# Second attention of a tower kernel: two heads at a time from 32-row strips of TensorE, keys masked by parity instead of by head

## The edit

The keys are masked by parity only (even or odd heads), for all heads at once: two instructions of 128x512 replace 16 of 128x256, in bf16 for the rough scores and in f32 for the scores. With the other parity at zero, a head is alone in a strip of 32 rows. Heads h and h+2 lie in neighbouring strips, and their products over 32 rows each are issued one after the other, t by t, into two banks. The shift is laid out so that each head's row lies in its own strip. DVE takes the largest of a pair in one reduction of 128x1024, where it took 128x512 per head. ACT keeps one exponential per head, and each releases its bank by itself. The f32 masks move from "att1" to the rough stage of "middle", behind its first two reductions. The order of work between the parts is kept: a pair takes four stretches where a head took two. Sizes of signals, tables and the small products follow.

```diff
@@ -54,6 +54,18 @@
 KC0 = [0, 86, 258]
 W2 = 471
 MASKED = -1e30
+
+
+PAIRS = [(4 * g + p, 4 * g + p + 2) for g in range(4) for p in range(2)]
+
+
+def place(h):
+
+    return h // 8, (h % 8) // 2, h % 2
+
+
+
+BY_ROW = [8 * c + 2 * r + p for r in range(4) for c in range(2) for p in range(2)]
 SLOPES = [float(np.float32(np.float32(2.0 ** (-8.0 / H)) ** np.float32(n + 1))) for n in range(H)]
 
 
...
@@ -298,16 +314,16 @@
         root32 = sb("root32", [32, T])
         root1 = sb("root1", [TT, 4, 3, 32])
         qr = sb("qr", [P, 4, T])
-        km = sb("km", [P, 4, 256])
+        km = sb("km", [P, 2, C, 256])
         q1b = qkb[:, 0:2, :]
-        kmb = qkb[:, 4:8, 0:256]
+        kmb = qkb[:, 4:8, 0:256].rearrange("p (e c) n -> p e c n", e=2)
         v1x = sb("v1x", [P, 2, H, 32])
         vlast = sb("vlast", [H, H, 32])
-        qlast = sb("qlast", [P, C, H])
+        qlast = sb("qlast", [P, C, 4, 32])
         klast = sb("klast", [P, C, H])
-        mlast = sb("mlast", [H, 1])
+        mlast = sb("mlast", [P, 1])
         mcol1 = sb("mcol1", [P, 2, H])
-        mtok1 = sb("mtok1", [P, 2, H])
+        mtok1 = sb("mtok1", [P, 2, 4, 32])
         shift1 = sb("shift1", [P, T], BF16)
         slast = sb("slast", [P, H], BF16)
         pklast = sb("pklast", [H, T])
...
@@ -920,7 +936,8 @@
                 pe.wait_ge(sin_done.sem, sin_done.at(i, 4))
                 pe.wait_ge(last_ready.sem, last_ready.at(i, 1))
                 for c in range(C):
-                    m = mm(PS[0:H, 4, 0:T], qlast[:, c, :], qr[:, 2 + c, :], c == 0, c == C - 1)
+                    m = mm(PS[:, 4, 0:T], qlast[:, c, :, :].rearrange("p r n -> p (r n)"), qr[:, 2 + c, :],
+                           c == 0, c == C - 1)
                 m.then_inc(rough_last.sem, 1)
                 for t in range(2):
                     for c in range(C):
...
@@ -930,32 +947,33 @@
                 yield
 
                 pe.wait_ge(q1b_ready.sem, q1b_ready.at(i, 1))
-                for h in range(H):
-                    if h >= 2:
-                        pe.wait_ge(rowmax1.sem, rowmax1.at(i, h - 1))
-                    else:
-                        pe.wait_ge(last_max.sem, last_max.at(i, h + 1))
-                    pe.wait_ge(kmb_ready.sem, kmb_ready.at(i, h + 1))
+                pe.wait_ge(last_max.sem, last_max.at(i, 2))
+                for n, pair in enumerate(PAIRS):
+                    pe.wait_ge(kmb_ready.sem, kmb_ready.at(i, n % 2 + 1))
+                    if n:
+                        pe.wait_ge(rowmax1.sem, rowmax1.at(i, n))
                     for t in range(2):
-                        m = mm(PS[:, 4 + h % 2, 256 * t:256 * t + 256], q1b[:, h // 8, t * P:(t + 1) * P],
-                               kmb[:, h % 4, :])
+                        for x, h in enumerate(pair):
+                            c, r, e = place(h)
+                            strip = slice(32 * r, 32 * r + 32)
+                            m = mm(PS[:, 4 + x, 256 * t:256 * t + 256], q1b[strip, c, t * P:(t + 1) * P],
+                                   kmb[strip, e, c, :])
                     m.then_inc(rough1.sem, 1)
-                    if h % 2:
-                        yield
+                    yield
                 pe.wait_ge(max1_ready.sem, max1_ready.at(i, 1))
                 for t in range(2):
-                    m = mm(PS[0:H, 4, t * P:(t + 1) * P], mtok1[:, t, :], ident[:, :])
+                    m = mm(PS[:, 4, t * P:(t + 1) * P], mtok1[:, t, :, :].rearrange("p r n -> p (r n)"), ident[:, :])
                 m.then_inc(max1_turned.sem, 1)
                 yield
                 pe.wait_ge(shift1_ready.sem, shift1_ready.at(i, 2))
 
                 for c in range(C):
                     mm(PS[0:H, 5, 0:T], klast[:, c, :], qr[:, c, :], c == 0, False)
-                mm(PS[0:H, 5, 0:T], identb[:, :], shift1[:, :], False, True)
+                mm(PS[0:H, 5, 0:T], rowselb[:, :], shift1[:, :], False, True)
                 pe.wait_ge(slast_ready.sem, slast_ready.at(i, 1))
                 for t in range(2):
                     for c in range(C):
-                        mm(PS[:, 4, H * t:H * t + H], qr[:, 2 + c, t * P:(t + 1) * P], qlast[:, c, :],
+                        mm(PS[:, 4, H * t:H * t + H], qr[:, 2 + c, t * P:(t + 1) * P], qlast[:, c, :, 0:4],
                            c == 0, False)
                     m = mm(PS[:, 4, H * t:H * t + H], onesb[:, :], slast[:, :], False, True)
                 m.then_inc(last_scores.sem, 1)
...
@@ -976,24 +994,33 @@
                                False, loose=True)
                         for h in heads:
                             k = 32 * (h % 4)
-                            mm(PS[k:k + 32, 2 + g % 2, 256:257], v1x[:, t, h, :], pqlast[:, t, h:h + 1], False,
+                            j = BY_ROW.index(h)
+                            mm(PS[k:k + 32, 2 + g % 2, 256:257], v1x[:, t, h, :], pqlast[:, t, j:j + 1], False,
                                False, loose=True)
                     mm(PS[:, 2 + g % 2, 0:T], vlast[:, 4 * g:4 * g + 4, :], pklast[:, :], False, True,
                        loose=True).then_inc(pv1.sem, 1)
 
-                for h in range(H):
-                    c = h // 8
-                    if h >= 2:
-                        pe.wait_ge(probs1.sem, probs1.at(i, h - 1))
-                    pe.wait_ge(km_ready.sem, km_ready.at(i, h + 1))
+                for n, pair in enumerate(PAIRS):
+                    pe.wait_ge(km_ready.sem, km_ready.at(i, n % 2 + 1))
                     for t in range(2):
-                        o = PS[:, h % 2, 256 * t:256 * t + 256]
-                        mm(o, km[:, h % 4, t * P:(t + 1) * P], qr[:, c, 0:256], True, False)
-                        m = mm(o, identb[:, h:h + 1].broadcast_to([P, P]), shift1[:, 0:256], False, True)
+                        cols = slice(256 * t, 256 * t + 256)
+                        for x, h in enumerate(pair):
+                            c, r, e = place(h)
+                            strip = slice(32 * r, 32 * r + 32)
+                            if n and t == 0:
+                                pe.wait_ge(probs1.sem, probs1.at(i, 2 * n - 1 + x))
+                            mm(PS[:, x, cols], km[strip, e, c, t * P:(t + 1) * P], qr[strip, c, 0:256], True, False)
+                        for x, h in enumerate(pair):
+                            c, r, e = place(h)
+                            strip, j = slice(32 * r, 32 * r + 32), BY_ROW.index(h)
+                            m = mm(PS[:, x, cols], rowselb[strip, j:j + 1].broadcast_to([32, P]),
+                                   shift1[strip, 0:256], False, True)
                     m.then_inc(scores1.sem, 1)
                     yield
-                    if h % 4 == 1 and h > 4:
-                        context(h // 4 - 1)
+                    yield
+                    if n % 2 == 0 and n:
+                        context(n // 2 - 1)
+                    yield
                     yield
                 context(3)
                 yield
...
@@ -1243,7 +1270,7 @@
                 yield
                 yield from idle(8)
                 act.wait_ge(max1_turned.sem, max1_turned.at(i, 1))
-                A(shift1[0:H, 0:256], PS[0:H, 4, 0:256], ACT.Copy, scale=-1.0).then_inc(shift1_ready.sem, 1)
+                A(shift1[:, 0:256], PS[:, 4, 0:256], ACT.Copy, scale=-1.0).then_inc(shift1_ready.sem, 1)
                 yield
                 act.wait_ge(last_scores.sem, last_scores.at(i, 1))
                 A(pklast[:, :], PS[0:H, 5, 0:T], ACT.Exp).then_inc(last_probs.sem, 1)
...
@@ -1257,15 +1284,18 @@
                     act.wait_ge(pv1.sem, pv1.at(i, g + 1))
                     A(zz[:, g, :], PS[:, 2 + g % 2, 0:T], ACT.Copy).then_inc(z_ready.sem, 1)
 
-                for h in range(H):
-                    if h % 4 == 2 and h > 4:
-                        keep(h // 4 - 1)
-                    yield
-                    act.wait_ge(scores1.sem, scores1.at(i, h + 1))
-                    if h >= 8:
-                        act.wait_ge(pv1.sem, pv1.at(i, h // 4 - 1))
-                    A(pr1[:, h % 8, :, :], PS[:, h % 2, :].rearrange("p (t n) -> p t n", t=2), ACT.Exp)\
-                        .then_inc(probs1.sem, 1)
+                for n, (h, _) in enumerate(PAIRS):
+                    if n % 2 and n > 1:
+                        keep(n // 2 - 1)
+                    yield
+                    act.wait_ge(scores1.sem, scores1.at(i, n + 1))
+                    if n >= 4:
+                        act.wait_ge(pv1.sem, pv1.at(i, n // 2 - 1))
+                    for x in range(2):
+                        A(pr1[:, h % 8 + 2 * x, :, :], PS[:, x, :].rearrange("p (t n) -> p t n", t=2), ACT.Exp)\
+                            .then_inc(probs1.sem, 1)
+                    yield
+                    yield
                     yield
                 keep(3)
                 yield
...
@@ -1577,38 +1609,38 @@
                     yield
 
```

(88 more changed lines are left out.)

## The computation

```python
qkv = jnp.einsum('bsc,oc->bso', x, w_qkv).reshape(B, S, 3, H, D)      # H = 16, D = 16, S = 257
q = layer_norm(qkv[:, :, 0], q_gamma, q_beta)
k = layer_norm(qkv[:, :, 1], k_gamma, k_beta)
v = qkv[:, :, 2]
q, k = apply_rope(q, k)
attn = jnp.einsum('bqhd,bkhd->bhqk', q * D ** (-0.5), k)
attn = jax.nn.softmax(attn, axis=-1)
out = jnp.einsum('bhqk,bkhd->bqhd', attn, v).reshape(B, S, C)
```

## Baseline

| what | value |
|---|---|
| profiled execution: time, span | 6142.29 us is the median; the profiled span is 6135.6 us |
| PE busy | 5165.2 us (84%), 35108 matmul records |
| DVE busy | 3323.9 us (54%) |
| ACT busy | 1643.1 us (27%) |
| POOL busy | 769.8 us (13%) |
| chain that ended last, by engine | PE 61%, DVE 25%, issue 9%, ACT 4% |
| one steady stretch of 190 us (1970 to 2160): PE busy, granted clock | 165.8 us, 0.88 |
| its part from 2060 to 2098: PE busy, granted clock | 34.6 us, 1.00 |
| its part from 2098 to 2115: PE busy, granted clock | 13.7 us, 0.70 |
| exponential of one head (ACT, 128x512) | 595 ns, 512 of them |
| mask of one head's f32 keys (DVE, 128x256) | 409 ns, 512 of them |

### One profiled run, no edit

One profiled execution on the slowest core, in us unless ns is written; L12 is line 12 of the kernel. 1 busy time (PEld: TensorE's weight loads), 2 busy tenths in 40 slices (PEclk: granted clock), 3 DMA queues, 4 the chain that ended last, 5 costly groups with the idle time before them and its releaser, 6 DMA issues.

```text
span 6135.6 us, 101495 instructions
## 1 busy us (share of the span) xinstructions
PE 5165.2 (84%) x35108; PEld 3767.9 (61%) x35108; DVE 3323.9 (54%) x11156; ACT 1643.1 (27%) x3617; POOL 769.8 (13%) x1764
## 2 busy tenths in 40 slices
PE   4788888888888888888888888888888888888567
PEld 3566666666666666666666666666666666665255
DVE  4555555566555555664555556655555555554443
ACT  2232233222322332223223322232233222321100
POOL 1201111111011111110111111101111111000000
PEclk8888899988888999888889898888898988888677
DMA  1000000000000000000000000000000000000000
GB/s 52 4 3 5 3 5 4 5 5 5 3 5 3 5 4 5 5 5 3 5 3 5 4 5 5 5 3 5 3 5 4 5 5 3 3 1 4 24 0 0
DMA packets 19027, 34.42 MB, mean 6 GB/s; under 512 B 3102, under 2 KB 12560, under 8 KB 17856
## 3 DMA queue, kind: packets, MB, share of 16 engines
q1 hardware_dynamic: 10048, 18.85, 1.0%
q10 hardware_dynamic: 8448, 8.42, 0.5%
HBM read 18.78 MB, written 8.50 MB: 4 GB/s over the span
## 4 chain that ended last, share of the span: by engine, by line
PE 61%; DVE 25%; issue 9%; ACT 4%; DMA 0%; DVEq 0%; SPq 0%; POOL 0%; ACTq 0%; POOLq 0%
PE PS L678 60%; DVE t_mtok L1601 3%; DVE t_qkb L1586 2%; DVE t_qk L1471 2%; DVE PS L1480 2%; ACT t_h L1162 1%; DVE t_smalla L1403 1%; DVE t_mtok L1480 1%; DVE t_sq L1572 1%; DVE t_qr L1574 1%; DVE t_rsum L1641 1%; ACT t_qkb L1185 1%; DVE t_y L1499 1%; ACT t_qkb L1189 1%; DVE t_smalla L1404 1%
## 5 line engine op out<-in xcount | busy, mean ns | idle before, releaser
L678 PE MATMUL PS<-t_qk 128*86 128x214 f32 (+2 forms) x3072 | 709.7, 343 | 132.4 <-issue 128.3
L678 PE MATMUL PS<-t_shift,t_identb 128*128 128x256 bf16 (+4 forms) x2592 | 696.1, 270 | 0.0
L678 PE MATMUL PS<-t_qr,t_km 128*128 128x256 f32 x2048 | 647.2, 412 | 17.3 <-ACT t_pqlast L1250 17.3
L678 PEld LDWEIGHTS PS<-t_qk 128*86 128x86 f32 x3072 | 454.8, 183 | 247.0 <-issue 177.8
L1494 DVE SCALAR_TENSOR_TENSOR t_att<-t_relm,PS 86x470 f32<-86x470 f32 x512 | 327.1, 639 | 388.5 <-PE PS L678 349.5
L1202 ACT ACTIVATE t_att<-t_att 86x470 f32<-86x470 f32 x512 | 303.7, 593 | 865.5 <-DVE t_att L1494 828.9
L678 PE MATMUL PS<-t_qkb 128*128 128x256 bf16 (+3 forms) x2560 | 413.6, 289 | 129.9 <-ACT t_qkb L1189 66.9
L1480 DVE CUSTOM_DVE_ANT_0 PS<-PS,t_biasq 86x86 f32<-86x86 f32 (+2 forms) x1536 | 436.0, 352 | 86.7 <-PE PS L678 86.4
L678 PEld LDWEIGHTS PS<-t_qkb 128*86 128x86 bf16 (+2 forms) x2560 | 228.2, 133 | 336.7 <-issue 106.9
L678 PEld LDWEIGHTS PS<-t_qr,t_km 128*128 128x128 f32 x2048 | 349.2, 203 | 118.3 <-issue 25.9
L1628 DVE TENSOR_SCALAR t_km<-t_qr,t_headmask 128x256 f32<-128x256 f32 x512 | 193.8, 409 | 386.2 <-PE PS L678 385.3
(11 more groups left out here) (305 smaller groups left out, 9216.6 us busy)
## 6 DMA issues: line engine op xcount, KB each, us to landing
t_img<-in_x SPq DMA_DIRECT2D x32, 256.0 KB, 2.6
out_tokens<-t_osb ACTq DMA_DIRECT2D x32, 172.0 KB
out_tokens<-t_osb ACTq DMA_DIRECT2D x32, 85.0 KB
t_wq<-in_wq SPq DMA_DIRECT2D x1, 1024.0 KB
t_wo<-in_wo SPq DMA_DIRECT2D x1, 1024.0 KB
t_wq<-in_ew SPq DMA_DIRECT2D x1, 1024.0 KB, 6.9
t_wo<-in_ew SPq DMA_DIRECT2D x1, 1024.0 KB, 9.0
t_biasq<-in_ew SPq DMA_DIRECT2D x1, 1024.0 KB, 12.2
```

What stands on the lines that cost most here:

```text
L678: return pe.matmul(o, l, r, start=start, stop=stop, skip_group_check=loose)
```

## Measured

The edit cost 5.0% of the run time.

The changed kernel takes 6447.87 us (median of 4 runs, 6439.74 to 6461.2) against 6143.69 us before: a ratio of 1.0497, 95% interval 1.0479 to 1.0515. It is 5% slower, where about 3% faster was forecast.

The account below looks back on a forecast made before the run. The prediction took TensorE to set the pace in att1 and VectorE's masks and maxima in the rough stage. It summed 6142 - 190 + 16 to about 5965 us, with a range of 5870 to 6080 us.

Parts of the forecast that it names:

- Row strips overlap: In att1, two heads in different row strips cost TensorE what one head did, so 8.6 us of its work an image go.
- 190 us off the unbroken piece of att1: About eleven of sixteen heads lie where TensorE runs unbroken in att1; some 6 us an image saved, 190 us for 32.
- The pair's waits: Two exponentials in a row hold back ACT's other work, perhaps 0.5 us an image, 16 us in all.
- The rough stage: Fourteen of sixteen masks go, but a longer reduction and two f32 masks come: between 1 us gained and 1 us lost an image.
- The strongest way slower: Strips do not overlap, the 8.6 us stay, reduction and exponentials cost 1.5 us an image: about 6190 us; slower overall given 0.08.

## Looking back

### Why the prediction was wrong

**The main cause.** The change made the kernel slower because products over 32 rows leave TensorE at half clock for longer than products over 128 do: the mean granted clock fell from 0.879 to 0.781, which is 1485 us at half clock before and about 2829 us after. Two results show that this is the cause and not a companion. A variant that ran one head at a time in the order and with the waits of the kernel before, its products over the head's 32 rows, took 6984.88 us at a clock of 0.746; it had TensorE busy 39.82 of 40 us at a clock of 0.51, where the kernel before was busy 31.28 of 33 us at 1.00. And the changed kernel with a head's worth of full-row work added in the slot where each pair's second head had stood took 6227.92 us at 0.867, against 6447.87 without that work. The same work over 32 rows gave 6727.91 us at 0.781.

**Row strips overlap: right in kind, with the saving put a little too high.** The prediction reasoned from column strips that a pair of heads would cost TensorE what one head had cost, 1.08 us. At full clock the trace shows 1.28 us for a pair, so a pair saves 0.88 us and an image 7.0 us where 8.6 were counted. The products beside the strips pay as well: sixteen records of a projection between two pairs took 3.68 us, where eight of them between two heads had taken 1.74 us. The Trainium skill, "TensorE: Matmul & The Clock Gate", "Why this matters for your kernels", says that a product over 32 rows takes as long as one over 128 and that the gain is concurrency; the traces agree with both, at full clock: an f32 product over 32 rows run by itself took 0.44 us to the next start and one over 128 rows 0.43 us, and a pair took 1.28 us where two heads had taken 2.16.

**190 us off the unbroken piece of att1: the step that failed.** The prediction took some 6 us an image off att1, "and a little more where the granted clock is below 1". It took the clock of the trace before as given and counted only columns; its sum has no term for a clock that the change itself lowers. From att1's first score product to the first product behind it that is the same in both kernels, the time did not fall by 6 us but rose by 5.4 us, from 56.6 us at a clock of 0.91 to 62.0 us at 0.70. (The sum as written, 6142 - 190 + 16, is 5968 us; the 3 us of rounding change nothing.)

**What was not in the sum: the stretch behind att1.** No term covered it, as its work was not changed, and it lost as much: 93.6 us at 0.87 became 99.9 us at 0.79. The last heads of att1 had given TensorE full-row work between the short products that wait for VectorE, and the clock over those 24 us was 0.79; with strips it stayed at 0.50 for 23 us there, and the stretch behind began at half clock. Full-row work in the slots of all eight second heads brought that stretch back to 93.6 us, in the first two slots alone it did not (100.0 us), and neither did work over 32 rows in all eight (100.2 us). By the shown image, 5.4 + 6.4 - 1.1 = 10.7 us, or 341 us for 32; by the means of 27 images it is 9.8 us, or 313 us. The measured loss is 304 us.

**The pair's waits: present, but a start and not the sum.** The prediction allowed 0.5 us an image for two exponentials in a row. They hold ACT's copies back, and TensorE's idle time before the normalization grew from 1.52 us, when a second head filled part of it, to 2.60 us. In two of three images the clock first falls in that idle time, 4 us into att1. With work in the second head's slot it mostly falls 11 us in instead, and that is so for work over 32 rows too; but then it is back after 6.8 us with full rows and after 20.4 us with strips. So the idle time moves the fall, and the rows decide how long it lasts; a filled gap without full rows made the kernel slower (6727.91 us). Full-row work put ahead of the pair left the 2.60 us and did not help: 6802.8 us at 0.800. With all slots filled over 128 rows the kernel is still 1.5% slower than before, with about the same columns for TensorE. The edges between strips and full-row products may be the most of it: 0.2 us in each pair and some 0.2 us in its neighbours would be about 100 us for 256 pairs, an estimate from the rows above, against 86 us measured. No run takes that apart.

**The rough stage: right in kind.** Between 1 us gained and 1 us lost an image was counted; it gained 1.1 us in the shown image (23.77 to 22.65) and 1.6 us in the mean, with a pair's reduction at 1.23 us where 1.3 was estimated.

**The strongest way slower: wrong one.** It was put in strips that do not overlap, at 6190 us. They overlapped, and the time was 258 us above even that.

**What stays open.** The runs tell 32 rows from 128 at equal columns and equal slots. They do not tell whether rows, array cells or something that goes with them is counted, since the number of columns of the array was not varied. That the overlap itself lowers the clock further was not tried alone.

### What to carry to other kernels

Before small products are packed into row strips of TensorE to save its time, look at the granted clock of that stretch and of the next: a fall to half about doubles the time of what is streamed under it (four records of 257 columns took 1.14 us at full clock and 2.08 us at half), and a stretch that is not touched can pay for it. When stretches of two kernels are compared, take marks with the same work between them; the order of products can shift a mark that looks natural. A full-row product that looks wasteful may be what holds the clock up; where it must go, check what fills its slot, and judge by the granted clock beside the time. Here a filler helped in the gap and over all rows (6227.92 us); in front of the pair (6802.8 us), or over 32 rows (6727.91 us), it made the kernel slower.

### What was not expected of the hardware

- TensorE busy 39.82 of 40 us stayed at a clock of 0.51 on a mix with 32-row products, while 31.28 of 33 us with 128-row products ran at 1.00. The Trainium skill, "TensorE: Matmul & The Clock Gate", Part 1, says that the clock is set by how busy TensorE has been. The traces agree that idleness can bring a fall (in 18 of 27 images of the changed kernel the clock first falls within 2.60 us of idle time; in the other nine it is down before), and disagree if busy means time with a product in flight.
- From a fall at the same place, 11 us into att1, the same sequence of products brought the clock back after 6.8 us with its added work over 128 rows, and after 20.4 us with that work over 32.
- A full-row product right ahead of a pair of strips cost more than its columns: the halves of a pair started 1.37 us apart with it and 1.08 us apart with the same columns over 32 rows.
- Adding 8.6 us of full-row TensorE work an image to the changed kernel made it 3.3% faster (6447.87 to 6227.92 us; by the ratios to the kernel before, 1.0146 / 1.0497 = 0.967).
